# A four-network graph kernel: rounding on ScalarE, tables loaded as rows, a bias moved into the residual, a new order of issue

## The edit

- ScalarE, which writes `gf`, also rounds it to `gh`; VectorE no longer does.
- The small tables that stand down the partitions (`b1T`, `g1T`, `beta1T`, `g2T`, `awT`, and a new `b2T`) are loaded as rows into one tile, transposed once by TensorE and copied by ScalarE. The broadcast tables and the small tables are issued from SyncE instead of ScalarE.
- `b2` is added to `beta1T`, so that `hT`, which is the residual and the input of `ff1`, holds it; tiny matmuls of W1 and `b2`, once for each layer, give what is then subtracted from `b1T`. The matmul of ones and `b2` in `ff2` and the split of `b2` into bf16 rows go. The residual matmuls come after the first piece of `gh`.
- The loads of weight pieces are spread anew (`PIECES_AT`), and all tables of steps have new values.

```diff
-FF1_AT = (11, 92, 132, 292)
-GELU_AT = (11, 128, 272, 337)
-GH_AT = (61, 201, 306, 361)
-GL_AT = (57, 153, 242, 396)
-FF2_AT = (239, 294, 437, 439)
-FF2_LOW_AT = (338, 346, 478, 484)
...
-N_AT = (229, 785, 2208)
-N_RS = (182, 817, 2189)
-N_Z = (243, 830, 2265)
-N_ZT = (297, 913, 2316)
-PIECES_AT = (60, 260)
...
+FF1_AT = (0, 17, 227, 245)
+GELU_AT = (105, 132, 328, 374)
+GH_AT = (172, 192, 383, 437)
+GL_AT = (198, 240, 304, 493)
+FF2_AT = (313, 329, 454, 541)
+FF2_LOW_AT = (322, 507, 527, 583)
...
+N_AT = (268, 744, 2191)
+N_RS = (284, 937, 2210)
+N_Z = (319, 766, 2249)
+N_ZT = (423, 1039, 2323)
+PIECES_AT = ((-3, 60), (-3, 270), (-1, 330), (0, 40), (0, 260), (1, 60), (1, 260), (2, 60), (3, 60), (4, 60), (5, 60), (6, 60))
...
-        b2s = sb("b2s", [65, L * DX], BF16)
-        onesb = sb("onesb", [65, P], BF16)
...
+        NB1, NG1, NAW = L * FC, L * KC, LX * 2 * KC
+        NCOL = NB1 + 4 * NG1 + NAW
+        cols = sb("cols", [P, NCOL])
+
+        def columns(at, n, c):
+            return cols[:, at:at + n].rearrange("p (l c) -> p l c", c=c)
+        b1T = columns(0, NB1, FC)
+        g1T, beta1T, g2T, b2T = [columns(NB1 + k * NG1, NG1, KC) for k in range(4)]
+        awT = cols[:, NB1 + 4 * NG1:NCOL].rearrange("p (l t c) -> p l t c", l=LX, t=2)
+        b2hl = sb("b2hl", [P, L, KC, 2], F32R)
...
+        rows = wh[0:NCOL, 0, 0:P]
...
+            def load_tables():
+                for k in range(KC):
+                    for dst, src in ((gamma2, g2), (betab2, beta2)):
+                        sp.dma_start(dst[:, :, k * (P + 2):k * (P + 2) + P],
+                                     src.rearrange("(a l) d -> a l d", a=1)[:, :, k * P:(k + 1) * P]
+                                     .to_broadcast([P, L, P])).then_inc(i_tabs.sem, 16)
+                sp.dma_start(awb, attn_w[1:L, :].rearrange("(a l) (t d) -> a l t d", a=1, t=2)
+                             .to_broadcast([P, LX, 2, D])).then_inc(i_tabs.sem, 16)
...
             load_x(0, 0, 0)
             load_adjM(0, 0, 0)
-            for k in range(2):
-                load_x(0, 0, 1 + k)
-                load_piece(k)
+            load_piece(0)
+            load_piece(1)
+            load_x(0, 0, 1)
+            load_tables()
+            load_x(0, 0, 2)
             load_x(0, 0, 3)
 
             def init(h, o):
-
-                if h == 1 and 0 <= o + 2 < len(pieces) // 2 - 1:
-                    load_piece(2 * (o + 3))
-                    load_piece(2 * (o + 3) + 1)
+                k = piece_at(h, o)
+                if k is not None and k + 2 < len(pieces):
+                    load_piece(k + 2)
+                if (o, h) == (1, 1):
+                    load_small()
...
-            for l in range(LX):
-                for t in range(2):
-                    act.dma_start(awT[:, l, t, :], attn_w[l + 1, t * D:(t + 1) * D].rearrange("(c p) -> p c", p=P),
...
-            act.wait_ge(*i_b2z(0, 1))
-            for k in range(3):
-                rows = b2x[32 * k:32 * k + 1, :].rearrange("a (l d) -> a l d", l=L)
-                for c in range(KC):
-                    act.dma_start(rows[:, :, c * (P + 2):c * (P + 2) + P],
-                                  b2.rearrange("(a l) d -> a l d", a=1)[:, :, c * P:(c + 1) * P]).then_inc(i_b2x.sem, 16)
+            at = 0
+            for src, n in ((b1, NB1), (g1, NG1), (beta1, NG1), (g2, NG1), (b2, NG1), (attn_w[1:L, :], NAW)):
+                act.dma_start(rows[at:at + n, :], src.rearrange("l (c p) -> (l c) p", p=P)).then_inc(i_colrows.sem, 16)
+                at += n
+            act.wait_ge(*i_colsT(0, 1))
+            act.activation(cols[:, :], ps[:, TB, 0:NCOL], ACT.Copy).then_inc(i_colsready.sem, 1)
...
+                if h in GH_AT:
+
+                    p = GH_AT.index(h)
+                    act.wait_ge(*gf_ready(n, p + 1))
+                    if p >= NS:
+                        act.wait_ge(*g_used(n, p + 1 - NS))
+                    elif exists(it, o - 1):
+                        act.wait_ge(*g_used(before, FP + p + 1 - NS))
+                    act.activation(gh[:, (FP * o + p) % NS, :], gf[:, (FP * o + p) % NG, :],
+                                   ACT.Copy).then_inc(gh_ready.sem, 1)
...
+                if (o, h) == (-LEAD, 300):
+                    dve.wait_ge(*i_colsready(0, 1))
+                    dve.tensor_copy(b2hl[:, :, :, 0], b2T[:, :, :]).then_inc(i_b2.sem, 1)
+                    dve.wait_ge(*i_b2(0, 1))
+                    dve.tensor_tensor(b2hl[:, :, :, 1], b2T[:, :, :], b2hl[:, :, :, 0].bitcast(F32), ALU.subtract)
+                    dve.tensor_tensor(beta1T[:, :, :], beta1T[:, :, :], b2T[:, :, :], ALU.add).then_inc(i_b2.sem, 1)
+                if (o, h) == (-1, 312):
...
-                    dve.wait_ge(*i_b2x(0, i_b2x.per))
-                    for l in range(LX):
-                        for t in range(2):
-                            for j in range(KC):
-                                at = l * DX + j * (P + 2)
-                                dve.tensor_tensor_reduce(spare[0:65, 4 * l + 2 * t + j, 0:P], b2x[:, at:at + P],
-                                                         dirs[0:65, l, t, j * P:(j + 1) * P], 1.0, 0.0, ALU.mult, ALU.add,
-                                                         dot[0:65, l, t, j:j + 1])
...
-                    dve.tensor_copy(b2s[:, :], b2x).then_inc(i_b2.sem, 1)
-                    dve.wait_ge(*i_b2(0, 4))
-                    dve.tensor_tensor(b2r, b2x, b2s[:, :], ALU.subtract).then_inc(i_b2.sem, 1)
...
+                if h == 1 and o in range(0, SL, NSTR):
+                    l = o // NSTR
+                    dve.wait_ge(*i_fold_b(0, l + 1))
+                    for t in range(2):
+                        i = dve.tensor_tensor(b1T[:, l, :], b1T[:, l, :], ps[:, TB, 0:2 * FC].rearrange(
+                            "p (c t) -> p c t", t=2)[:, :, t], ALU.subtract)
+                        if t == 0:
+                            i.then_inc(i_b1.sem, 1)
+                            dve.wait_ge(*i_b1(l, 1))
+                    i.then_inc(i_b1.sem, 1)
...
-                if h in GH_AT:
-
-                    p = GH_AT.index(h)
-                    dve.wait_ge(*gf_ready(n, p + 1))
-                    if p >= NS:
-                        dve.wait_ge(*g_used(n, p + 1 - NS))
-                    elif exists(it, o - 1):
-                        dve.wait_ge(*g_used(before, FP + p + 1 - NS))
-                    dve.tensor_copy(gh[:, (FP * o + p) % NS, :], gf[:, (FP * o + p) % NG, :]).then_inc(gh_ready.sem, 1)
...
                 if p == 0:
                     if exists(it, o - 1):
                         pe.wait_ge(*xn_ready(Seg(it, SL, o - 1), 1))
-                    for g in range(GM):
-
-                        pe.matmul(y[g], onesb[:, :], b2s[:, l * DX:(l + 1) * DX], start=True, stop=False,
-                                  skip_group_check=True)
-
-                        for k in range(KC):
-                            pe.matmul(y[g][:, k * P:k * P + P + 2], hT[s][:, k, g * P:(g + 1) * P],
-                                      resI[:, min(l, LX - 1), (2 - 2 * k):(2 - 2 * k) + P + 2], start=False, stop=False,
-                                      skip_group_check=True)
+                if p == 0 and o == 0 and isinstance(it, int) and it == 0:
+                    pe.wait_ge(*i_dir(0, 3))
+                    pe.wait_ge(*i_lo(0, PPL))
                 pe.wait_ge(*gh_ready(n, p + 1))
                 for w in (W2h, W2l):
                     for c in (2 * p, 2 * p + 1):
                         for g in range(GM):
                             m = c % 2 * CM + g * P
-                            pe.matmul(y[g], gh[:, r, m:m + P], w[:, l, c, :], start=False, stop=False,
+                            pe.matmul(y[g], gh[:, r, m:m + P], w[:, l, c, :], start=(w is W2h and c == 0), stop=False,
+                                      skip_group_check=True)
+                if p == 0:
+                    for g in range(GM):
+                        for k in range(KC):
+                            pe.matmul(y[g][:, k * P:k * P + P + 2], hT[s][:, k, g * P:(g + 1) * P],
+                                      resI[:, min(l, LX - 1), (2 - 2 * k):(2 - 2 * k) + P + 2], start=False, stop=False,
                                       skip_group_check=True)
 
             def ff2_low(it, o, p):
...
 
             def init(h, o):
                 if (o, h) == (0, 0):
-                    pe.wait_ge(*i_b2(0, i_b2.per))
-                    pe.wait_ge(*i_dir(0, 3))
+                    pe.wait_ge(*i_b2(0, 2))
                 if h == 0 and o in range(0, SL, NSTR):
-                    pe.wait_ge(*i_lo(0, PPL * (o // NSTR + 1)))
+                    l = o // NSTR
+                    pe.wait_ge(*i_lo(0, PPL * (l + 1) if l else KC))
+                    if l:
+                        pe.wait_ge(*i_b1(l - 1, 2))
+                    for c in range(FC):
+                        for w in (W1h, W1l):
+                            for k in range(KC):
```

(154 more changed lines are left out.)

4 lines of the change are left out of this document (removed).

## What the kernel has to compute

```python
def layernorm(x, gamma, beta): ...
mask = adjacency_matrix.astype(jnp.float32) + jnp.eye(n) > 0
for l in range(3):                       # network 0, d = 256
    si = x @ attn_w[l, :d]; sj = x @ attn_w[l, d:]
    scores = si[:, :, None] + sj[:, None, :] + attn_b[l]
    scores = jnp.where(scores >= 0, scores, 0.2 * scores)
    attn = softmax(where(mask, scores, -inf))
    h = layernorm(x + einsum('bij,bjd->bid', attn, x), g1[l], beta1[l])
    ff = gelu(h @ W1[l] + b1[l]) @ W2[l] + b2[l]      # 256 -> 1024 -> 256
    x = layernorm(h + ff, g2[l], beta2[l])
...
h = relu(_layernorm(x)); x = x + _L0_gnn_ref(h, adj, ...)   # above
h = relu(_layernorm(x)); x = x + _L1_gnn_ref(h, adj, ...)   # one-head attention, elu
h = relu(_layernorm(x)); x = x + _L2_gnn_ref(h, adj, ...)   # eight-head attention
h = relu(_layernorm(x)); x = x + _L3_gnn_ref(h, adj, ...)   # label counts @ bias, dense
```

## Where the time went without the edit

| | before |
|---|---|
| median of 3 runs | 2249.09 us (2243.29 to 2250.89) |
| the profiled execution, time | 2247.68 us |
| its span | 2246.0 us |
| TensorE busy in it | 1967.0 us (88%) |
| VectorE busy | 1766.2 us (79%) |
| ScalarE busy | 1423.5 us (63%) |
| GpSimd busy | 1143.1 us (51%) |
| mean granted TensorE clock | 0.955 |

### Its profile

The page is one execution under the profiler, slowest core; times in us unless marked ns, Lnnn a source line. Parts: engine busy times, 40 slices in busy tenths (PEclk is TensorE's granted clock), DMA queues, the critical chain, the costliest instruction groups (busy, mean ns, idle before and its releaser), DMA issues.

```text
span 2246.0 us, 45316 instructions
## 1 busy us (share of the span) xinstructions
PE 1967.0 (88%) x14980; PEld 1805.9 (80%) x14980; DVE 1766.2 (79%) x5746; ACT 1423.5 (63%) x3691; POOL 1143.1 (51%) x1229
## 2 busy tenths in 40 slices
PE   1899899988999889998999889998899989999746
PEld 1799788978889788987888779897888888888633
DVE  6877977878778787878878788887878888777663
ACT  1555585746868466765757558684676757575353
POOL 2456655456545564556545565555655555555300
PEclk9899999999999999999999999999999999999865
DMA  4201010110001110111101100011110101010010
GB/s 123 72 14 39 6 44 20 51 39 23 25 20 55 34 43 24 34 30 30 44 20 50 37 23 28 20 56 34 33 34 25 39 29 44 20 44 25 20 48 29
DMA packets 75902, 79.99 MB, mean 36 GB/s; under 512 B 10850, under 2 KB 66180, under 8 KB 75652
## 3 DMA queue, kind: packets, MB, share of 16 engines
q1 hardware_dynamic: 65472, 73.68, 10.3%
q10 hardware_dynamic: 10180, 3.20, 0.6%
HBM read 68.21 MB, written 8.65 MB: 34 GB/s over the span
## 4 chain that ended last, share of the span: by engine, by line
PE 40%; DVE 22%; ACT 18%; issue 9%; POOL 8%; DMA 2%; ACTq 1%; DVEq 0%; POOLq 0%; SPq 0%
PE ps L1450 9%; ACT u L899 6%; PE ps L1303 5%; PE ps L1475 4%; PE ps L1484 4%; PE ps L1431 3%; DVE st L948 3%; PE ps L1369 3%; PE ps L1318 3%; ACT gf L927 3%; PE ps L1390 2%; POOL gl L739 2%; POOL rstd L692 2%; DVE z L960 2%; PE ps L1432 2%
## 5 line engine op out<-in xcount | busy, mean ns | idle before, releaser
L739 POOL TENSOR_TENSOR gl<-gf,gh 128x512 fp32r<-128x512 f32 x384 | 555.3, 1446 | 759.9 <-DVE gh L1293 759.9
L927 ACT ACTIVATE gf<-ps,b1T 128x256 f32<-128x256 f32 x768 | 322.3, 474 | 139.3 <-PE ps L1450 125.0
L1450 PE MATMUL ps<-hTh,W1h 128*128 128x256 f32 x1536 | 341.8, 304 | 0.0
L1450 PE MATMUL ps<-hTl,W1h 128*128 128x256 f32 x1536 | 311.4, 284 | 5.7 <-POOL hTl L716 5.7
L1450 PE MATMUL ps<-hTh,W1l 128*128 128x256 f32 x1536 | 312.1, 285 | 0.0
L1475 PE MATMUL ps<-W2h,gh 128*128 128x258 f32 x1536 | 261.0, 292 | 6.5 <-DVE gh L1293 6.2
L1293 DVE CAST gh<-gf 128x512 fp32r<-128x512 f32 x384 | 182.0, 476 | 92.3 <-ACT gf L927 92.1
L1450 PEld LDWEIGHTS ps<-hTh,W1h 128*128 128x128 f32 x1536 | 245.6, 191 | 8.3 <-issue 3.1
L1475 PE MATMUL ps<-W2l,gh 128*128 128x258 f32 x1536 | 248.5, 284 | 0.0
L1450 PEld LDWEIGHTS ps<-hTl,W1h 128*128 128x128 f32 x1536 | 240.3, 191 | 6.8 <-POOL hTl L716 6.8
L1450 PEld LDWEIGHTS ps<-hTh,W1l 128*128 128x128 f32 x1536 | 239.7, 191 | 0.0
(11 more groups left out here) (229 smaller groups left out, 4494.4 us busy)
## 6 DMA issues: line engine op xcount, KB each, us to landing
u<-target_rows SPq DMA_DIRECT2D x60, 512.0 KB, 3.9
xc<-in_x_dram SPq DMA_DIRECT2D x64, 128.0 KB, 2.6
xt<-in_x_dram SPq DMA_DIRECT2D x16, 512.0 KB, 4.6
out_dram<-V SPq DMA_DIRECT2D x15, 512.0 KB, 3.3
u<-in_L_gnn_W_dram SPq DMA_DIRECT2D x12, 512.0 KB, 3.7
adjM<-in_adj_dram SPq DMA_DIRECT2D x32, 128.0 KB, 2.1
adjT<-in_adj_dram SPq DMA_DIRECT2D x15, 256.0 KB, 3.9
xc<-target_rows SPq DMA_DIRECT2D x4, 512.0 KB, 4.3
```

What stands on the lines that cost most here:

```text
L739: pool.tensor_tensor(gl[:, (FP * o + p) % NS, :], gf[:, (FP * o + p) % NG, :], gh[:, (FP * o + p) % NS, :].bitcast(F32), ALU.subtract).the ...
L927: i = act.activation(gf[:, (FP * o + p) % NG, c * CM:(c + 1) * CM], ps[:, FF1 + p % 2, c * CM:(c + 1) * CM], ACT.Gelu, bias=b1T[:, l, 2 * ...
L1450: ins = pe.matmul(ps[:, FF1 + p % 2, c % 2 * CM:(c % 2 + 1) * CM], w[:, l, k, c * P:(c + 1) * P], v[s % 2][:, k, :], start=(i == 0 and k = ...
```

## Expected

The prediction took TensorE, busy 1967.0 of 2246.0 us, to set the pace; from 2249 us it took 23 for matmuls, 15 for the start and 25 for the wait for z, giving 2186 us, range 2125 to 2250.

## Timing with the edit

Run time went down by 3.2%.

The changed kernel takes 2173.84 us (median of 4 runs, 2169.6 to 2176.78) against 2247.85 us before (also of 4): ratio 0.9683, 95% interval [0.9668, 0.9698], or 74 us less.

A forecast was written before the change was run, and what follows sets the result against it.

The forecast's parts named there:

- A VectorE with less to do gives z earlier: TensorE's 100.4 us wait for VectorE's normalised z: less VectorE work and more steps before the transposes give back 25 us.
- 192 matmuls are worth 23 us: TensorE's stream: dropping the ones-and-b2 matmuls, two per each of 96 segments at 0.12 us, saves about 23 us.
- The tiny correction matmuls: TensorE: the matmuls that correct b1 come three times in all and cost a few us.
- The start gains 15 us: Kernel start, 35 us of ScalarE load issue and VectorE's b2 split: fewer, wider loads and no split gain 15 us.
- The way to the other side: 384 roundings queue behind ScalarE's exponentials and Gelus, each holding TensorE 0.25 us, 96 us in all: about 2282 us; slower 0.13.
- ScalarE's load: ScalarE's busy time: 384 roundings at 597 ns raise it from 1423.5 to some 1640 us, still below TensorE.

## Afterwards

### Why the prediction came out right, and where its reasons failed

The prediction said 2186 us, 2125 to 2250; the measured time is 2173.84 us. The sign and the size were right. The reasons were right in part, and that the sum came so near is luck: its gains for fewer matmuls and for the start, 23 and 15 us, came to 8.5 us together, and where it took 25 us for a shorter wait for z, the order and the rounding gave 62.5.

- **The main cause.** The new order and the rounding on ScalarE, as a pair, make the gain: with these two alone the kernel took 2182.37 us against 2244.91, 62.5 of the 74 us. Neither helps alone: the order alone took 2522.54 us (278 more), the rounding alone 2359.64 us (116 more). The added losses, 394 us, turn into a gain of 62.5 when both are made. (The order alone differs from the change's in one step, at which VectorE and GpSimd would otherwise wait for each other.)
- **How the pair works.** The new order places TensorE's transposes of z further behind VectorE's statistics (155, 295 and 132 steps instead of 68, 128 and 108); the chain of statistics, GpSimd's root and the normalising then mostly ends before TensorE comes to them, and its wait there fell from 100.4 to 8.8 us. That the distance counts was shown by putting it back in the changed kernel: 149 us more, with 155.7 us of waiting for z. In the new order VectorE stands long for ScalarE: its wait for `tE`, the rectified scores that it needs next, rose from 45.5 us to 167.4 with the rounding on VectorE, and to 197.5 in the change. Work behind such a wait is late, however ready its data are. With the rounding on VectorE it is the rounding that is late: in the changed kernel with that part undone, 2505.28 us, TensorE waited 160.0 us for it, 86 of them while VectorE stood for `tE` and 59 while VectorE was at other work. On ScalarE, which has just written the data, TensorE waits 1.8 us for it. The Trainium skill (PSUM — Partial Sum Buffer, section Engine vs sequencer instructions) calls the queues of ScalarE, VectorE and GpSimd strict FIFO; the trace agrees, where a rounding with its data ready stood behind a wait of 4.40 us.
- **"A VectorE with less to do gives z earlier" failed as a mechanism.** The forecast took 25 us for VectorE's relief and more distance together. Relief alone, the rounding moved in the old order, left the wait for z at 110.8 us and cost 116 us. More distance alone, in the old order (131, 155 and 137 steps, so less than the change has at the second), left 64.2 us of the wait and gained nothing: 2263.52 us, at a lower granted clock than before. The term was also too small: the pair gave 62.5 us. What stays open is which of the many steps moved at once are needed beside the distance.
- **"192 matmuls are worth 23 us" was too much.** Put back as matmuls with zeros into the changed kernel, behind the wait for the rounding, they cost 13 us. Taken out in the old order, together with the new loads, they left the later rounds at 263.5 us against 263.3, and from first to last rounding TensorE's busy time fell by 5 us while its idle time rose from 161.8 to 174.0. So TensorE's stream, busy for 88% of the time, did not by itself set the old pace, and time freed on it became waiting. How much the lower granted clock of that run (0.944 to 0.954, against 0.958 to 0.963) has to do with it stays open, and no run takes out these matmuls and nothing else. The tiny correction matmuls, put at a few us and left out of the sum, kept TensorE busy for 8.0 us in the first round of that run.
- **"The start gains 15 us" was right for the start, and wrong for the sum.** The first rounding starts at 52.9 us instead of 68.7. But with bias and loads alone, where it starts at 53.0, 7.9 us were lost in the first round, and the kernel was not measurably faster (0.9990 [0.9980, 1.0001]). On top of the pair, bias and loads together are worth some 8.5 us (2182.37 to 2173.84, from runs on two occasions): the first rounding starts 20 us earlier than with the pair alone, and the stretch from first to last rounding is 12 us longer.
- **The way to the other side**, roundings that queue behind ScalarE's exponentials and Gelus and hold TensorE for 96 us, is real, but in the old order: with the rounding alone on ScalarE the kernel lost 116 us, of which TensorE stood 21.1 us for the rounding itself and longer for other things. In the new order, where TensorE waits 1.8 us for it, the steps of the rounding fit ScalarE's.
- **ScalarE's load was overrated.** The forecast had some 1640 us of busy time (its own figures, 1423.5 us and 384 times 597 ns, make 1653); it is 1543.3. The rounding is not the reason: one takes 632 ns in the mean, near the 597 ns taken for it, and with the rounding alone moved ScalarE is busy for 1642.5 us. But the new order also needs fewer loads of the tables for ScalarE's functions: 221 instead of 279, at 1283 ns each, 74 us less.

### What to carry to other kernels

When several engines are 50 to 90% busy, as here, the length of a round can be a matter of who waits in whose queue; look for work whose data are ready and that stands behind an instruction that waits. An order of issue and the place of an operation can only be judged together: both parts of a good pair can be losses alone, so test the pair before dropping either. Work taken off the busiest engine need not shorten a round by its own time; adding the same work again shows cheaply how much of it counts.

### What was not expected of the hardware

TensorE's granted clock differs between kernels that give it nearly the same work. With order and rounding alone it issued 14980 matmuls and was busy for 1945.4 us at a mean granted clock of 0.966; the whole change issues 14885 and is busy for 1959.6 us at 0.954. Over four executions each the clock was 0.962 to 0.967 and 0.954 to 0.961. In each of six rounds in the middle both have one wait of about 4 us for the matmul that opens network 0's scores with the mask. In the round shown it was 4.07 us in the change, and the ten microseconds around it show a clock of 0.66; in the pair alone 3.60 us, with 0.95 and 0.88 in the two tens around and behind it. The change, then the pair; a wait stands in brackets behind the matmul that it held up, and a stretch has start and end, length, busy time and instructions of TensorE, its weight loads, VectorE, ScalarE and GpSimd, then granted clock, DMA share and GB/s:

```profile
733.68 0.37 PE L1293 MATMUL ps<-neg,identb 128*128 128x256 bf16 x1 [4.07 <-DVE wh L1037]
730.00:740.00 10.00, 6.32 (x35) 6.35 (x36) 8.83 (x25) 0.00 (x0) 6.61 (x9) 0.66 0.00 0
```

```profile
747.98 0.27 PE L1306 MATMUL ps<-neg,identb 128*128 128x256 bf16 x1 [3.60 <-DVE wh L1037]
740.00:750.00 10.00, 6.40 (x48) 6.00 (x48) 8.54 (x35) 3.01 (x6) 7.19 (x10) 0.95 0.04 11
750.00:760.00 10.00, 10.00 (x64) 9.55 (x63) 8.25 (x26) 6.44 (x17) 2.29 (x3) 0.88 0.00 0
```

So in these stretches the clock stood at its lower level, 1.2 GHz of 2.4, for part of the time around such a wait. This may be why the change gains nothing per round over the pair (255.0 us against 254.0) though it has 24 matmuls less in each; no run tested it by itself.

The rounding, a copy of ScalarE from SBUF to SBUF, cost little more than ScalarE's copy of the same size from PSUM: 628 ns against 597 in the median for 128x512, and 613 against 588 at the shortest. The Trainium skill (ScalarE: Activation LUTs, section What ACT_TABLE_LOAD costs) gives 186 ns and 0.833 ns an element for an activation with immediate scale and bias, which is an estimate of 613 ns for 512; the trace agrees for the shortest of the roundings, and the copies from PSUM lie below it.
